# Moving a data-dependent branch from VectorE to GpSimd in a three-block attention and expert kernel

## The chip, the cores and the metric

The kernel runs on one core of a Trainium2 chip. The metric is the device time of one execution in microseconds (us). The engines are named as in the profile: PE (TensorE), DVE (VectorE), ACT (ScalarE), POOL (GpSimd) and SP (SyncE, which only issues transfers here).

## The reference, cut to what matters

The input x is 16 sequences of 64 rows of 256; each has a context of 256 rows. Three blocks follow each other, each on the LayerNorm of x and added to x.

1. Cross-attention to the context with 16 heads of 16. Its weights are a sparsemax of the scores, not a softmax:

```python
def sparsemax(x):
    x = x - jnp.max(x, axis=-1, keepdims=True)
    zs = -jnp.sort(-x, axis=-1)
    rho = jnp.arange(1, L + 1, dtype=x.dtype)
    cssv = jnp.cumsum(zs, axis=-1) - 1.0
    support = zs > cssv / rho
    k = jnp.maximum(jnp.sum(support, axis=-1, keepdims=True), 1)
    tau = jnp.take_along_axis(cssv, k - 1, axis=-1) / k
    return jnp.clip(x - tau, 0.0)
```

2. Self-attention in windows of 7 rows, with a softmax, on keys and values that pass a shared 16 x 16 matrix.
3. Eight experts (256 to 1024 and back, with an exact GELU); a router with a softmax sends each row to its two best.

All of it is in float32. Sparsemax needs for each row of scores a number u = -tau for which the sum of max(score + u, 0) over 256 scores is 1.

## The kernel before, in words

**Tiles and stages.** The 1024 rows are eight tiles of 128 rows (two sequences each). The first two blocks run as a software pipeline with four stages, F, M, B and C. F makes queries, keys, values and scores; M searches u for the 16 x 128 rows of scores of a tile; B turns u into weights and goes on to the logits of the windows and their exponential; C ends the second block and makes the router's logits. In a pass each engine works on tile t in F, t - 1 in M, t - 2 in B and t - 3 in C (`passes`, L944). So there is one pass with F alone, one with F and M, a first back pass with F, M and B, five full passes with all four, one with M, B and C, one with B and C and one with C alone. Behind them the rows are scattered into lists by expert, the experts run block by block, and the results are gathered and added.

**What sets the order.** The table ORDER (L51) gives for each engine the order of the steps of one pass, written out by hand. An engine runs its list strictly in order; between engines there are semaphores alone. A step that an engine has nothing to do for, such as F:stats on PE and ACT or C:logits on POOL, does nothing. Eight PSUM banks are shared by the steps (BANKS, L73), and a product waits until the bank's last content has been read.

**The search for u (M).** POOL makes a first guess from the statistics of the scores (`pool_start`, L837; steps F:start0 and F:start1, the last operation L855 writes u_it). Five rounds follow. In each, ACT sums eleven of the sixteen rows (L610, three groups called sums00 to sums02 in round 0) and DVE five (L740), and DVE takes a secant step (`dve_update`, L749). Round 0's update is L764 to L789.

**The flag.** After round 4 DVE tests whether a sum is still off by over 0.001 (`dve_general`, L791; the result is far, L799). In the next pass, where the tile is in B, PE multiplies far by ones to have the count of such rows on every partition (step B:flag, L399). DVE's step B:tau then does five things in a row: it copies the count out of PSUM as the integer flag (L803), loads it into a register (L806), branches (L807) over an exact search of 24 rounds (L808 to L835), raises the semaphore tau (L657), and waits for PE's transposition of u (L414), which waits for tau; then it copies uT (L661). The search is there for inputs whose secant steps don't converge.

**The steps around it.** On PE the list begins C:turn2 (L492), B:flag (L399), C:attend2 (L506), B:again0 (L409), B:tau (L414), B:weights0 (L422). attend2 needs ACT's copies of turn2's banks; again0 reuses the bank that attend2 filled, and so waits for ACT's copy o2T (L593, step C:attend2 on ACT). weights0 ends in the copies aT by ACT (L555) and DVE (L667); again1, weights1, queries (L358), attend (L437), proj and out (L340) follow. The LayerNorm of each stage is DVE's statistics (L308, L311), POOL's rstd (L317, L319) and DVE's L323: step F:stats and F:norm with LayerNorm 0, B:out and B:norm2 with 1, C:proj and C:norm3 with 2. On POOL, F:xb (L866) adds a bias to x for DVE's B:out, B:windows (L876, tile e) takes the row maximum off the window logits for ACT's exponential (L582), B:sum2 (L881) scales it, C:proj also copies x2 (L886), and C:router copies xn3 (L889).

**Transfers on POOL's queue.** `pool_first_experts` (L1143) issues three loads of expert weights ahead of the first back pass: wup and wdn of expert 0 and wup of expert 1. wdn of expert 1 comes in `pool_before_last` (L1201), as its buffer holds other things in the passes; the scatter of rows (L1198) follows on the same queue.

Of the kernel before, what the change touches and what calls it, by code (L numbers as in the profile page):

```python
# [20 lines left out]
ALU = mybir.AluOpType  # L21
# [28 lines left out]

ORDER = {  # L51
    "PE": """
        C:turn2 B:flag C:attend2 B:again0 F:stats B:tau B:weights0 F:norm B:again1 B:weights1 F:queries B:attend
        C:proj B:out F:keys B:norm2 C:router B:qkv F:scores0 F:scores1 B:latent B:windows F:scores2 C:logits F:scores3
        F:v0 F:v1""",
    "ACT": """
        C:turn2 F:stats C:attend2 M:sums00 M:sums01 B:weights0 M:sums02 F:norm M:sums10 B:weights1 M:sums11 M:sums12
        B:attend M:sums20 M:sums21 M:sums22 B:norm2 F:keys M:sums30 C:router B:qkv F:scores0 B:latent F:scores1
        M:sums31 M:sums32 F:scores2 F:scores3 B:exp2 M:sums40 M:sums41 M:sums42""",
    "DVE": """  # L60
        B:tau F:stats M:sums00 F:norm B:weights0 M:sums01 M:sums02 M:update0 B:weights1 F:queries M:sums10 M:sums11
        M:sums12 M:update1 M:sums20 C:proj B:out M:sums21 B:norm2 C:norm3 M:sums22 M:update2 B:qkv M:sums30 M:sums31
        M:sums32 B:latent F:start0 B:windows M:update3 C:logits M:sums40 B:sum2 F:start1 M:sums41 M:sums42 F:v0
        M:update4 M:general F:v1""",
    "POOL": """
        F:stats C:proj B:out C:router C:logits F:xb F:start0 B:windows B:sum2 F:start1""",
}
ORDER = {engine: [tuple(x.split(":")) for x in text.split()] for engine, text in ORDER.items()}
LAG = {"F": 0, "M": 1, "B": 2, "C": 3}
# [48 lines left out]
def program(nc, a, out):  # L118
    with ExitStack() as ctx:
        def sb(name, shape, dt=F32):  # L120
            return ctx.enter_context(nc.sbuf_tensor(name, shape, dt))
# [3 lines left out]
        def sem(name):  # L125
            if name not in sems:
                sems[name] = ctx.enter_context(nc.semaphore(name))
            return sems[name]
# [7 lines left out]
        def ps(name):  # L136
            return bank[WHERE[name][0]]

        def full(name, t):

            return sem(f"bank{WHERE[name][0]}_full"), fills_till(name, t)
# [4 lines left out]
        def emptied(name):  # L146
            return sem(f"bank{WHERE[name][0]}_free"), 1

        def read_out(name, t):

            return sem(f"bank{WHERE[name][0]}_free"), fills_till(name, t)
# [62 lines left out]
        off16 = sb("off16", [P, BT * NJ])  # L214
        far = sb("far", [P, 1])
        flag = sb("flag", [P, 1], U32)

        aT = sb("aT", [P, BT * G, KC, 2, P])
        oT = sb("oT", [P, KC, P])
# [123 lines left out]
        def parted(eng):  # L343

            eng.sem_inc(sem(f"parted_{eng.engine.name}"), 1)
# [306 lines left out]
                last.then_inc(*emptied(step))  # L652

        def dve_back(dve, step, t, n, i):
            if step == "tau":
                dve_general_run(dve, t, i)
                dve.sem_inc(sem("tau"), 1)  # L657
                dve.wait_ge(*full("uT", t))
                if after_first(t):
                    dve.wait_ge(*full("t7", t - 1))  # L660
                dve.tensor_copy(uT[:, :], ps("uT")[:, 0:P]).then_inc(*emptied("uT"))  # L661
# [68 lines left out]
        def dve_evals(dve, it, half, t, i):  # L730
# [10 lines left out]
                                                in1=zeros[:, :], op0=ALU.add, op1=ALU.max, accum_out=f_it[:, it, b, j:j + 1])  # L741
            last.then_inc(sem("sum_dve"), 1)

        u_rows = u_out[:, :, 0:BT * KC].rearrange("p g (b c) -> p b g c", c=KC)

        def by_group(x):
            return x.rearrange("p (b g c) -> p b g c", b=BT, c=KC)
# [50 lines left out]
            dve.wait_ge(*due("off_step", t, 2))  # L798
            dve.tensor_scalar(far[:, :], off[:, :], OFF_BY, 1.0, ALU.is_gt, ALU.mult).then_inc(sem("off_step"), 1)  # L799

        def dve_general_run(dve, t, i):
            dve.wait_ge(*full("fl", t))
            dve.tensor_copy(flag[:, :], ps("fl")[:, 0:1]).then_inc(*emptied("fl"))  # L803
            dve.wait_ge(*read_out("fl", t))
            parted(dve)
            rows_far = dve.value_load(flag[0:1, 0:1], min_val=0, max_val=P)  # L806
            with dve.If(rows_far > 0):  # L807
                u = u_it[:, EVALS, :, :].rearrange("p b j -> p (b j)")  # L808
                s = s_sb[i][:, :, :, :].rearrange("p b j k -> p (b j) k")
                jk = [junk[:, m // NJ, m % NJ, :] for m in range(ND)]  # L810
                gt = tmp[:, :, :].rearrange("p m j -> p (m j)")
                dve.tensor_tensor(gt[:, 0:BT * NJ], st[i][:, :, :, 1].rearrange("p b j -> p (b j)"), st[i][:, :, :, 4].rearrange("p b j -> p (b j)"), op=ALU.add)
                dve.drain()
                dve.tensor_scalar(u, gt[:, 0:BT * NJ], -0.5, 1.0 / LC, ALU.mult, ALU.add)
                dve.drain()
                with dve.Fori(0, NEWTON):
                    for j0 in range(0, BT * NJ, len(jk)):
                        js = range(j0, min(j0 + len(jk), BT * NJ))
                        for j in js:
                            dve.scalar_tensor_tensor(out=jk[j - j0], in0=s[:, j, :], scalar=u[:, j:j + 1], in1=zeros[:, :],  # L820
                                                     op0=ALU.add, op1=ALU.max, accum_out=gt[:, j:j + 1])
                        dve.drain()
                        for j in js:
                            dve.tensor_scalar(jk[j - j0], jk[j - j0], 0.0, 0.0, ALU.is_gt, ALU.add, accum_out=gt[:, 16 + j:17 + j])
                        dve.drain()
                    dve.tensor_scalar(gt[:, 32:48], gt[:, 16:32], 1.0, 1.0, ALU.max, ALU.mult)
                    dve.drain()
                    dve.reciprocal(gt[:, 48:64], gt[:, 32:48])
                    dve.drain()
                    dve.scalar_tensor_tensor(out=gt[:, 64:80], in0=gt[:, 0:16], scalar=-1.0, in1=gt[:, 48:64], op0=ALU.add, op1=ALU.mult)  # L830
                    dve.drain()
                    dve.tensor_tensor(u, u, gt[:, 64:80], op=ALU.subtract)
                    dve.drain()
                dve.tensor_copy(u_rows, by_group(u))
                dve.drain()  # L835

        def pool_start(pool, b, t, i):  # L837

# [27 lines left out]
                pool.tensor_tensor(xb[i][:, :], xin[i][:, :], bor[:, :], op=ALU.add).then_inc(sem("xb"), 1)  # L866

        def pool_back(pool, step, t, n, i):
            if step == "out":
                ln_rstd(pool, 1, t)  # L870
                if after_first(t):
                    pool.wait_ge(*read_out("pr", t - 1))
                pool.tensor_tensor(x1b[:, :], x1[:, :], bpr[:, :], op=ALU.add).then_inc(sem("x1b"), 1)
# [263 lines left out]
        def pool_up(pool, e, i):  # L1137
            pool.dma_start(wup[i][:, :, :], up_d[:, :, bass.ds(e, 1), :].rearrange("p c e f -> p c (e f)")).then_inc(sem(f"w_exp{i}"), 16)
# [4 lines left out]
        def pool_first_experts(pool):  # L1143
            parted(pool)
            pool_expert(pool, 0, 0)
            pool_up(pool, 1, 1)

        def pool_weights(pool):

# [51 lines left out]
        def pool_before_last(pool):  # L1201

            pool.wait_ge(*full("t7", T - 1))
            pool_down(pool, 1, 1)
            pool_scatter(pool, 0, end=EARLY)

        def pool_gather(pool):
# [167 lines left out]
```

## Time and profile before

| | us |
|---|---|
| median of 3 runs | 685.01 (684.55 to 687.54) |
| the profiled execution | 686.97 |
| its span, first to last instruction | 685.3 |
| busy in the span: PE, PE's weight loads | 495.2, 403.6 |
| busy: DVE, ACT, POOL | 370.8, 356.1, 172.8 |

The passes with all stages lie between 122 and 378 us, the experts between 508 and 657 us. An engine's busy time is the time of its instructions; idle time is put down to what ended it. All durations in the text are from the one profiled execution, which was 1.96 us over the median.

### The profile page before, as it was taken

To read this page: it belongs to the slowest core of one execution; us is meant where nothing else is said; L and a number is where in the kernel's file an instruction comes from. 1 tells how busy PE (TensorE), PEld (TensorE's weight loads), DVE (VectorE), ACT (ScalarE), POOL (GpSimd) and SP (SyncE) were. 2 spreads that over 40 slices of the span, in tenths; PEclk is the share of its full clock that TensorE was granted. 3 is DMA by queue.
4 is the path that set the end of the run, shared out by engine and by line. 5 is a ranking of instruction groups with operands and counts; after the bars stand their busy time and mean duration, and the time that the engine had idled before them with its cause. 6 is when DMAs were issued, how large, how long until landed. Compare 5 with 4: busy or idle time off the path is not lost.

```text
span 685.3 us, 13795 instructions
## 1 busy us (share of the span) xinstructions
PE 495.2 (72%) x4612; PEld 403.6 (59%) x4613; DVE 370.8 (54%) x1421; ACT 356.1 (52%) x1145; POOL 172.8 (25%) x300
## 2 busy tenths in 40 slices
PE   1844795898798797797797663765339999989930
PEld 0523574676576575565665552654229999879920
DVE  1456789589599599599599577136221011001113
ACT  0369787788788788788788766111012213111100
POOL 3121414124224124125125012013711000100035
PEclk9976698597697697697697796685559999989975
DMA  8010501000000000991000000001312554441114
GB/s 262 0 39 1 204 22 39 2 2 12 29 1 18 25 1 19 361 347 44 3 2 0 3 1 0 2 1 31 122 49 79 213 184 168 137 155 46 31 55 144
DMA packets 32880, 48.92 MB, mean 71 GB/s; under 512 B 3760, under 2 KB 25264, under 8 KB 32816
## 3 DMA queue, kind: packets, MB, share of 16 engines
q1 hardware_dynamic: 24048, 24.55, 11.1%
q0 software_dynamic: 5888, 20.97, 9.0%
q10 hardware_dynamic: 2880, 2.62, 1.2%
q8 instruction: 31, 0.51, 0.3%
q14 instruction: 33, 0.27, 0.1%
HBM read 29.92 MB, written 18.22 MB: 70 GB/s over the span
## 4 chain that ended last, share of the span: by engine, by line
PE 40%; DVE 22%; ACT 14%; POOL 11%; issue 8%; DMA 3%; SPq 1%; POOLq 0%; DVEq 0%; ACTq 0%
ACT junk L610 11%; PE bank L1086 10%; PE bank L1096 9%; DVE junk L740 5%; PE bank L437 4%; PE bank L409 4%; DVE st_scores L727 2%; POOL guess L851 2%; PE bank L422 2%; POOL scores L1212 2%; PE bank L358 2%; POOL e L876 2%; DVE q L619 2%; PE bank L506 1%; DVE aT L667 1%
## 5 line engine op out<-in xcount | busy, mean ns | idle before, releaser
L610 ACT ACTIVATE junk<-scores,u_it 128x256 bf16<-128x256 f32 x440 | 217.0, 500 | 20.4 <-POOL u_it L855 11.7
L740 DVE SCALAR_TENSOR_TENSOR junk<-scores,u_it,zeros 128x256 bf16<-128x256 f32 x200 | 88.7, 491 | 2.6 <-POOL u_it L855 2.6
L610 ACT ACTIVATION_READ_ACCUMULATOR junk<-scores,u_it 128x1 f32 x440 | 84.9, 193 | 0.0
L1102 ACT ACTIVATE scores<-bank 128x512 f32<-128x512 f32 x38 | 22.7, 597 | 113.4 <-PE bank L1086 113.4
L1086 PE MATMUL bank<-xn1T,wup 128*128 128x128 f32 x608 | 75.2, 285 | 5.9 <-issue 5.9
L1086 PEld LDWEIGHTS bank<-xn1T,wup 128*128 128x128 f32 x608 | 74.7, 201 | 7.6 <-issue 6.7
L1096 PE MATMUL bank<-wdn,scores 128*128 128x256 f32 x304 | 68.8, 379 | 0.0
L1096 PEld LDWEIGHTS bank<-wdn,scores 128*128 128x128 f32 x304 | 56.3, 190 | 6.9
L334 PE MATMUL bank<-ident,xn 128*128 128x128 f32 x88 | 20.2, 328 | 50.0 <-DVE xn L323 39.9
L376 PE MATMUL bank<-wv,ctxT 128*128 128x256 f32 x128 | 47.7, 551 | 8.6 <-ACT scores L547 8.5
L317 POOL TENSOR_SCALAR ve<-mv 128x1 f32<-128x1 f32 x24 | 5.7, 238 | 172.8 <-DVE mv L311 172.1
L376 PEld LDWEIGHTS bank<-wv,ctxT 128*128 128x128 f32 x128 | 36.2, 290 | 22.3 <-ACT scores L547 14.0
L727 DVE BATCH_NORM_STATS2 st_scores<-scores 128x6 f32<-128x256 f32 x128 | 43.3, 411 | 10.2 <-ACT scores L547 9.8
L1120 DVE COPY xn<-bank 128x256 f32<-128x256 f32 x19 | 8.1, 424 | 72.7 <-PE bank L1096 43.9
L334 PEld LDWEIGHTS bank<-ident,xn 128*128 128x128 f32 x88 | 11.0, 158 | 61.2 <-DVE xn L323 37.2
L1114 DVE COPY xn1T<-bank 128x256 f32<-128x256 f32 x20 | 8.5, 424 | 65.2 <-PE bank L334 65.2
L547 ACT ACTIVATE scores<-bank 128x512 f32<-128x512 f32 x64 | 34.2, 606 | 13.3 <-PE bank L390 13.3
L437 PE MATMUL bank<-aT,vz 128*32 128x64 f32 x1024 | 36.7, 227 | 3.3 <-DVE aT L667 3.2
L437 PEld LDWEIGHTS bank<-aT,vz 128*32 128x32 f32 x1024 | 35.5, 112 | 5.5 <-ACT aT L555 4.2
L422 PE MATMUL bank<-uT,wdn 32*128 32x256 f32 x256 | 31.0, 625 | 3.1 <-DVE uT L661 3.1
L366 PE MATMUL bank<-ctxT,wk 128*128 128x512 f32 x64 | 31.9, 647 | 0.0
L1212 POOL DMA_INDIRECT scores<-results,slot x16 | 15.3, 957 | 63.6 <-SPq L1171 59.1
(161 smaller groups left out, 902.6 us busy)
## 6 DMA issues: line engine op xcount, KB each, us to landing
wup<-in_upT POOLq DMA_DIRECT2D x8, 1024.0 KB, 5.6
wdn<-in_downT POOLq DMA_DIRECT2D x8, 1024.0 KB, 8.0
lists<-zeros SPq DMA_DIRECT2D x1, 8192.0 KB, 27.7
ctxT<-in_ctxT SPq DMA_DIRECT2D x8, 512.0 KB, 3.7
results<-zeros SPq DMA_DIRECT2D x1, 3968.0 KB, 39.0
xn<-lists SPq DMA_DIRECT2D x20, 128.0 KB, 2.1
results<-xn ACTq DMA_DIRECT2D x20, 128.0 KB, 1.8
xin<-in_x SPq DMA_DIRECT2D x8, 128.0 KB, 2.1
```

The lines of the kernel that those rows point to most:

```text
L334: last = nc.tensor.transpose(dst[:, c * P:(c + 1) * P], src[:, c * P:(c + 1) * P], ident[:, :])
L366: last = mm(ps(f"k{c}")[:, :], wk[:, kk, c * P:(c + 1) * P], ctxT[i][:, kk, :], start=(kk == 0), stop=(kk == KC - 1))
L376: last = mm(ps(step)[:, j * D:(j + 1) * D], ctxT[i][:, kk, m:m + P], wv[:, kk, :], start=(kk == 0), stop=(kk == KC - 1))
L422: last = mm(ps(f"t{b * G + g}")[:, c * LC:(c + 1) * LC].rearrange("p (k q) -> p k q", q=P), pick[32 * g:32 * g + 32, b * KC + c, :], uT[32 ...
L437: last = mm(ps("av")[32 * g:32 * g + 32, c * P + b * L:c * P + (b + 1) * L], vz[i][:, 2 * b + kk, par, c * P + 32 * g:c * P + 32 * g + 32] ...
L547: act.activation(flat(s_sb[i][:, b, 2 * g:2 * g + 2, :]), ps(f"s{m}")[:, :], ACT.Copy).then_inc(*emptied(f"s{m}"))
L610: last = act.activation(junk[:, b, j, :], s_sb[i][:, b, j, :], ACT.Relu, bias=u_it[:, it, b, j:j + 1], accum_out=f_it[:, it, b, j:j + 1])
L727: last = dve.bn_stats(out=st[i][:, b, j, :], in_=s_sb[i][:, b, j, :])
L740: last = dve.scalar_tensor_tensor(out=junk[:, b, j, :], in0=s_sb[i][:, b, j, :], scalar=u_it[:, it, b, j:j + 1], in1=zeros[:, :], op0=ALU. ...
L1086: last = mm(bank[f // 4][:, (f % 4) * P:(f % 4 + 1) * P], wup[i][:, kk, f * P:(f + 1) * P], xeT[:, kk, :], start=(kk == 0), stop=(kk == KC ...
L1096: last = mm(bank[2][:, 0:D], hT[:, f, :], wdn[i][:, f, :], start=(f == 0), stop=(f == FC - 1))
L1212: pool.indirect_dma_start(out=gathered[:, k, t, :], out_offset=None, in_=results, in_offset=bass.IndirectOffsetOnAxis(ap=slot[:, k, t:t + ...
```

## The change

Four things change. DVE keeps only the copy of the flag, as a step B:flag of its own at the head of its list. POOL gets a step B:flag at the head of its list: register load, branch, the exact search (written anew for POOL, with halving sums in place of accumulators) and the semaphore tau. The search on POOL needs 2 x 256 elements a partition of scratch, which lie in the buffer wup of expert 1, so that expert's wup is loaded in `pool_before_last`, ahead of its wdn. And the lists of all four engines are set anew. The two short pieces that are left out below (`general`, a tile of 64 columns, and the view `spare_rows` on wup) only declare storage.

```diff
 ORDER = {
     "PE": """
-        C:turn2 B:flag C:attend2 B:again0 F:stats B:tau B:weights0 F:norm B:again1 B:weights1 F:queries B:attend
-        C:proj B:out F:keys B:norm2 C:router B:qkv F:scores0 F:scores1 B:latent B:windows F:scores2 C:logits F:scores3
+        C:turn2 B:flag C:attend2 B:again0 B:tau B:weights0 F:stats F:norm B:again1 B:weights1 F:queries B:attend
+        C:proj B:out F:keys B:norm2 C:router B:qkv F:scores0 F:scores1 B:latent B:windows C:logits F:scores2 F:scores3
         F:v0 F:v1""",
     "ACT": """
-        C:turn2 F:stats C:attend2 M:sums00 M:sums01 B:weights0 M:sums02 F:norm M:sums10 B:weights1 M:sums11 M:sums12
-        B:attend M:sums20 M:sums21 M:sums22 B:norm2 F:keys M:sums30 C:router B:qkv F:scores0 B:latent F:scores1
+        F:stats C:turn2 M:sums00 C:attend2 M:sums01 M:sums02 B:weights0 F:norm M:sums10 B:weights1 M:sums11 M:sums12
+        B:attend M:sums20 M:sums21 M:sums22 B:norm2 F:keys M:sums30 C:router B:qkv F:scores0 F:scores1 B:latent
         M:sums31 M:sums32 F:scores2 F:scores3 B:exp2 M:sums40 M:sums41 M:sums42""",
     "DVE": """
-        B:tau F:stats M:sums00 F:norm B:weights0 M:sums01 M:sums02 M:update0 B:weights1 F:queries M:sums10 M:sums11
-        M:sums12 M:update1 M:sums20 C:proj B:out M:sums21 B:norm2 C:norm3 M:sums22 M:update2 B:qkv M:sums30 M:sums31
-        M:sums32 B:latent F:start0 B:windows M:update3 C:logits M:sums40 B:sum2 F:start1 M:sums41 M:sums42 F:v0
-        M:update4 M:general F:v1""",
+        B:flag M:sums00 M:sums01 M:sums02 F:stats B:tau F:norm B:weights0 M:update0 M:sums10 M:sums11 B:weights1
+        M:sums12 F:queries M:update1 M:sums20 C:proj B:out M:sums21 C:norm3 B:norm2 M:sums22 M:update2 B:qkv M:sums30
+        M:sums31 M:sums32 B:latent F:start0 B:windows C:logits M:update3 M:sums40 B:sum2 F:start1 M:sums41 M:sums42
+        F:v0 M:update4 M:general F:v1""",
     "POOL": """
-        F:stats C:proj B:out C:router C:logits F:xb F:start0 B:windows B:sum2 F:start1""",
+        B:flag F:stats C:proj F:xb B:out F:start0 C:router B:windows B:sum2 C:logits F:start1""",
 }
...
         def dve_back(dve, step, t, n, i):
+            if step == "flag":
+                dve_flag(dve, t)
             if step == "tau":
-                dve_general_run(dve, t, i)
-                dve.sem_inc(sem("tau"), 1)
                 dve.wait_ge(*full("uT", t))
...
-        def dve_general_run(dve, t, i):
+        def dve_flag(dve, t):
             dve.wait_ge(*full("fl", t))
+            if after_first(t):
+                dve.wait_ge(*due("tau", t - 1))
             dve.tensor_copy(flag[:, :], ps("fl")[:, 0:1]).then_inc(*emptied("fl"))
-            dve.wait_ge(*read_out("fl", t))
-            parted(dve)
-            rows_far = dve.value_load(flag[0:1, 0:1], min_val=0, max_val=P)
-            with dve.If(rows_far > 0):
...
+        def pool_general_run(pool, t, i):
+            pool.wait_ge(*read_out("fl", t))
+            pool.wait_ge(*due("update_step", t, level(EVALS - 1, LEVELS[-1] - 1)))
+            parted(pool)
+            rows_far = pool.value_load(flag[0:1, 0:1], min_val=0, max_val=P)
+            with pool.If(rows_far > 0):
...
+                with pool.Fori(0, NEWTON):
+                    for j in range(BT * NJ):
+                        pool.tensor_scalar(over0[:, 0, :], s[:, j, :], u[:, j:j + 1], 0.0, ALU.add, ALU.max)
+                        pool.drain()
+                        pool.tensor_scalar(over0[:, 1, :], over0[:, 0, :], 0.0, 1.0, ALU.is_gt, ALU.mult)
+                        pool.drain()
+                        half = LC // 2
+                        while half > 1:
+                            pool.tensor_tensor(over0[:, :, 0:half], over0[:, :, 0:half], over0[:, :, half:2 * half], op=ALU.add)
+                            pool.drain()
+                            half //= 2
+                        pool.tensor_tensor(both[:, :, j:j + 1], over0[:, :, 0:1], over0[:, :, 1:2], op=ALU.add)
+                        pool.drain()
...
+            pool.sem_inc(sem("tau"), 1)
...
         def pool_back(pool, step, t, n, i):
+            if step == "flag":
+                pool_general_run(pool, t, i)
...
         def pool_first_experts(pool):
             parted(pool)
             pool_expert(pool, 0, 0)
-            pool_up(pool, 1, 1)
...
             pool.wait_ge(*full("t7", T - 1))
-            pool_down(pool, 1, 1)
+            pool_expert(pool, 1, 1)
             pool_scatter(pool, 0, end=EARLY)
```

The search's body is one row after another, 16 rows by 10 operations, each with a drain behind it: about 340 instructions on POOL in each of eight places, where DVE's had about 85.

## Rows read from the trace of the kernel before

**Rows 1.** Windows, one full pass: length, busy us of the engines (instructions), clock, DMA.

```profile
225.40:276.50 51.10, 42.26 (x455) 32.18 (x455) 41.58 (x164) 40.11 (x137) 15.52 (x31) 0.77 0.08 23
```

**Rows 2.** Chain that ended last, one full pass: start, us, what ran.

```profile
224.68 0.17 DVE far L799
...
227.50 2.09 PE bank L409 x32
...
253.66 1.28 DVE q L619 x4
...
264.92 0.21 POOL u_it L855
265.13 1.87 POOL e L876
...
267.02 1.06 ACT e L582
...
275.79 0.16 DVE far L799
```

**Rows 3.** Timeline of DVE, start of that pass: start, us, instruction, [idle before].

```profile
225.56 0.15 DVE L803 CAST flag<-bank 128x1 uint32<-128x1 f32 x1
230.03 0.29 DVE L661 COPY uT<-bank 128x128 f32<-128x128 f32 x1 [4.32 <-PE bank L414]
```

**Rows 4.** Single lines: count, shortest/median/longest ns, first and last start in us.

```profile
L803 DVE CAST flag<-bank x8: 145/147/158, 75.4 to 427.7; 128x1 uint32<-128x1 f32 x8
...
L657 DVEq EVENT_SEMAPHORE  x8: 21/21/21, 77.2 to 428.8; - x8
...
L1154 POOLq TENSOR_LOAD <-blocks x6: 289/292/660, 501.0 to 592.6; - x6
```

**Rows 5.** Timeline of ACT, start of the same pass.

```profile
226.86 0.39 ACT L593 ACTIVATE o2T<-bank 128x256 f32<-128x256 f32 x1 [2.54 <-PE bank L506]
```

**Rows 6.** Timeline of POOL, the same pass.

```profile
225.37 0.20 POOL L855 TENSOR_TENSOR u_it<-guess 128x8 f32<-128x8 f32 x1 [0.18 <-POOL guess L854]
...
248.13 0.39 POOL L886 COPY x_all<-x 128x256 f32<-128x256 f32 x1
...
248.94 0.67 POOL L319 TENSOR_TENSOR rstd<-ve,nhalf 128x1 f32<-128x1 f32 x1
...
250.84 0.59 POOL L889 COPY x_all<-xn 128x256 f32<-128x256 f32 x1 [0.54 <-DVE xn L323]
251.39 0.74 POOL L866 TENSOR_TENSOR xb<-xin,bor 128x256 f32<-128x256 f32 x1
```

**Rows 7.** Timeline of DVE, middle of the same pass.

```profile
247.08 0.42 DVE L671 TENSOR_TENSOR x<-bank,xb 128x256 f32<-128x256 f32 x1
...
248.12 0.18 DVE L311 BATCH_NORM_AGGREGATE mv<-st 128x2 f32<-128x6 f32 x1 [0.16 <-DVE st L308]
...
251.46 0.70 DVE L770 SCALAR_TENSOR_TENSOR tmp<-f_it,tmp 128x16 f32<-128x16 f32 x1
```

**Rows 8.** Timeline of PE, the same pass.

```profile
245.16 1.03 PE L340 MATMUL bank<-wo,oT 128*128 128x256 f32 x4
...
251.41 2.94 PE L456 MATMUL bank<-xn2T,wqkv 128*128 128x128 f32 x24
```

**Rows 9.** Timelines of ACT, POOL and DVE, the first back pass, in order of time.

```profile
75.72 0.51 ACT L610 ACTIVATE junk<-scores,u_it 128x256 bf16<-128x256 f32 x1 [2.90 <-POOL u_it L855]
...
77.06 0.94 POOL L1141 DMA_DIRECT2D wdn<-in_downT  x1
...
79.67 1.06 ACT L555 ACTIVATE aT<-bank 128x512 f32<-128x512 f32 x2
...
80.28 1.28 DVE L667 TENSOR_SCALAR aT<-bank 128x512 f32<-128x512 f32 x2
```

**Rows 10.** Timeline of POOL, the first scatter after the last load.

```profile
478.88 1.07 POOL L1198 DMA_INDIRECT lists<-x_all,list_slot  x1 [1.91 <-DVE list_slot L1024]
```

**Rows 11.** DMA issues: engine, count, KB each, median us to landing.

```profile
xn<-lists SPq DMA_DIRECT2D x20, 128.0 KB, 2.1
```

More of the change, by code:

```diff
@@ L216, in program @@
         flag = sb("flag", [P, 1], U32)
+        general = sb("general", [P, 64])
         aT = sb("aT", [P, BT * G, KC, 2, P])
@@ L742, in dve_evals @@
             last.then_inc(sem("sum_dve"), 1)
+        spare_rows = wup[1][:, 0, 0:2 * LC].rearrange("p (a k) -> p a k", a=2)
         u_rows = u_out[:, :, 0:BT * KC].rearrange("p g (b c) -> p b g c", c=KC)
@@ L799, in dve_general @@
             dve.tensor_scalar(far[:, :], off[:, :], OFF_BY, 1.0, ALU.is_gt, ALU.mult).then_inc(sem("off_step"), 1)
-        def dve_general_run(dve, t, i):
+        over0 = spare_rows
+        def dve_flag(dve, t):
             dve.wait_ge(*full("fl", t))
+            if after_first(t):
+                dve.wait_ge(*due("tau", t - 1))
             dve.tensor_copy(flag[:, :], ps("fl")[:, 0:1]).then_inc(*emptied("fl"))
-            dve.wait_ge(*read_out("fl", t))
-            parted(dve)
-            rows_far = dve.value_load(flag[0:1, 0:1], min_val=0, max_val=P)
-            with dve.If(rows_far > 0):
+        def pool_general_run(pool, t, i):
[4 more added lines that the diff above has]
+            with pool.If(rows_far > 0):
@@ L808, in dve_general_run @@
                 u = u_it[:, EVALS, :, :].rearrange("p b j -> p (b j)")
                 s = s_sb[i][:, :, :, :].rearrange("p b j k -> p (b j) k")
[L810 to L833, printed above, removed]
@@ L834, in dve_general_run @@
-                dve.tensor_copy(u_rows, by_group(u))
-                dve.drain()
+                gt = general[:, :]
+                both = gt[:, 0:32].rearrange("p (a j) -> p a j", a=2)
+                pool.tensor_tensor(gt[:, 0:BT * NJ], st[i][:, :, :, 1].rearrange("p b j -> p (b j)"), st[i][:, :, :, 4].rearrange("p b j -> p (b j)"), op=ALU.add)
+                pool.drain()
+                pool.tensor_scalar(u, gt[:, 0:BT * NJ], -0.5, 1.0 / LC, ALU.mult, ALU.add)
+                pool.drain()
@@ new lines, in pool_general_run @@
+                with pool.Fori(0, NEWTON):
[7 more added lines that the diff above has]
+                            pool.tensor_tensor(over0[:, :, 0:half], over0[:, :, 0:half], over0[:, :, half:2 * half], op=ALU.add)
+                            pool.drain()
+                            half //= 2
+                        pool.tensor_tensor(both[:, :, j:j + 1], over0[:, :, 0:1], over0[:, :, 1:2], op=ALU.add)
+                        pool.drain()
+                    pool.tensor_scalar(gt[:, 32:48], gt[:, 16:32], 1.0, 1.0, ALU.max, ALU.mult)
+                    pool.tensor_scalar(gt[:, 0:16], gt[:, 0:16], 1.0, 1.0, ALU.subtract, ALU.mult)
+                    pool.drain()
+                    pool.tensor_tensor(gt[:, 32:48], gt[:, 32:48], nhalf[:, 0:1].to_broadcast([P, 16]), op=ALU.pow)
+                    pool.drain()
+                    pool.tensor_tensor(gt[:, 48:64], gt[:, 32:48], gt[:, 32:48], op=ALU.mult)
+                    pool.drain()
+                    pool.tensor_tensor(gt[:, 48:64], gt[:, 0:16], gt[:, 48:64], op=ALU.mult)
+                    pool.drain()
+                    pool.tensor_tensor(u, u, gt[:, 48:64], op=ALU.subtract)
+                    pool.drain()
@@ L837, in pool_start @@
+                pool.tensor_copy(u_rows, by_group(u))
+                pool.drain()
+            pool.sem_inc(sem("tau"), 1)
         def pool_start(pool, b, t, i):
```

## The prediction

> **What bounds the kernel now.** I read the windows first. In a full pass (one that works on four tiles at once: F, M, B and C) PE is busy 42.3 of 51.1 us, DVE 41.6 and ACT 40.1 [rows 1]: no engine fills it, so a chain across engines sets its length. The chain that ended last gives that chain for one pass, from one far (L799, 224.68) to the next (275.79), 51.11 us [rows 2]. From far it goes over the flag's product and attend2 on PE, o2T on ACT, again0 on PE at 227.50, the weights and attend, the third pair of sums, then q at 253.66 (L619, behind the qkv product), the latent and window steps, start0 on GpSimd, e at 265.13 (L876), the exponential on ACT at 267.02, the last sums, update4 and far. The reader should see that it crosses GpSimd at start0 and e, and that e starts at 265.13, in the moment start0's last step ends (264.92 + 0.21).
>
> The third view is DVE's timeline where the pass begins: the flag is copied by 225.71, then DVE idles 4.32 us until the copy of uT at 230.03, released by PE's transposition [rows 3]. It looks like the price of the branch. It isn't: register load, compare and semaphore were through 0.95 us behind the copy in the last back pass (428.8 against 427.7 + 0.15) and 1.65 us in the first (77.2 against 75.4 + 0.15) [rows 4], while PE gets to the transposition only behind again0, at 227.50 + 2.09 = 229.59 [rows 2]. So the branch has 2.2 to 2.9 us of slack, and DVE waits for PE.
>
> **The change, step by step.**
>
> *The branch on GpSimd.* Eight branches leave DVE, eight stand on GpSimd ahead of its LayerNorm step. GpSimd's register load took 0.29 us, 0.66 at most [rows 4], like DVE's sequence; I take 1 to 1.7 us behind the flag's copy, so 226.7 to 227.4, against 229.59 plus the delay below. It costs nothing: again0 covers it, and with that cover gone all of it would be paid. What queues behind it on GpSimd is rstd of F, which needs DVE's mean at about 228.5 first and is wanted by DVE only behind uT. Unknown is how long a jump over some 340 instructions takes, against some 85 on DVE. Its bounds: nothing, and one transfer before the engine goes on, 2.1 us by a load of 128 KB [rows 11]. Both ends stay under 229.6 in a full pass.
>
> The Trainium skill (Runtime: NRT & Kernel Launch, Instruction fetch mechanics) says that instructions come in blocks of 256, that only two blocks are held, and that a taken branch to outside them waits for a fetch. That speaks against this change: 340 instructions pass a block's end for certain. By that rule, with the load's 2.1 us as an estimate of a fetch, the sum below would be 2.1 higher, all of it from the first back pass, where no again0 covers the branch.
>
> *DVE's first five sums* fill its 4.32 us. Good for DVE, but update0 needs ACT's eleven rows too and now stands behind weights0 in DVE's list: ACT, not DVE, gives its time.
>
> *ACT's first four sums move ahead of o2T.* o2T starts at 226.86 after 2.54 us of idleness [rows 5]. The first guess u_it is there at 225.57 [rows 6]; four rows at 0.49 (eight took 75.72 to 79.67 [rows 9]) end at 227.6, so o2T and again0 slip by 0.75 us. Of this some 0.6 reaches attend and the out product (DVE's aT no longer waits for xn). It is absorbed there: the product ended at 246.19 [rows 8], and DVE took it only at 247.08 [rows 7], 0.9 later; with its five sums done early DVE gets there no later than now. In the pass with M but no F, DVE isn't behind in that way, and the 0.75 stays.
>
> *xb moves ahead of B:out on GpSimd.* Now x_all is copied by 248.52, the mean of B:out is ready at 248.30 [rows 7], and rstd ends at 249.61 [rows 6]. In the new order xb (0.74 us) comes between, and xb itself waits for nothing by then: rstd ends at about 250.4, 0.8 later. Behind it wait norm2 on DVE, its transposition on PE, xn2T on ACT and qkv. L619 has little slack: two thirds of qkv's 2.94 us from 251.41 [rows 8] end at 253.37, and DVE is free at 253.66. Bounds 0 and 0.84; I take 0.65, as the product is the later of the two once it slips by more than 0.2 us. A small gain comes back: xb ran from 251.39 [rows 6] against update2, whose L770 took 0.70 us [rows 7].
>
> *The router's copy moves behind start0.* It ran 0.59 us at 250.84, off the chain [rows 6]; now it stands between start0 and e, and e started when start0 ended [rows 2]. Bounds 0.39 (the copy of x_all, same size [rows 6]) and 0.59; I take 0.45, near the copy that collides with nothing. It goes on through the exponential, which waits for e, to the last sums and far.
>
> *Edits at nothing.* PE's logits product ahead of scores2 waits for a bank that DVE's window step frees either way; scores2 slips behind it, and ACT has the wait for e to copy both. Without that cover the slip of one product, about 1 us, would be paid. klT behind scores1 is covered by DVE's vz step, which windows waits for as well. norm3 ahead of norm2 on DVE is covered by the rstd that norm2 waits for. F:stats on PE and ACT does nothing.
>
> *The load of wup for expert 1* leaves the start of the first back pass (where the two others end at 78.0 [rows 9]) and goes to the end, ahead of the scatter. There GpSimd waited 1.91 us for the slots [rows 10], more than the issue of a load (0.94 us [rows 9]): nothing, at most 0.3.
>
> *The first back pass* has no C and so no again0 behind an o2T. ACT's eleven rows now run ahead of its two aT copies: 75.72 + 11 × 0.49 + 1.06 = 82.2, where DVE's aT at 80.28 + 1.28 = 81.56 let again1 go [rows 9]. That is 0.6 us. If the branch comes at 79.5 instead of 77.2, behind the loads, it is 1.0.
>
> **The sum.** Five full passes at 0.65 + 0.45 = 1.1 give 5.5, the first back pass 0.6, the pass without F 0.75, the last two nothing: 6.9 us more. The profiled execution took 686.97 (span 685.3), so 693.8 for it; it stood 1.96 over the median of 685.01, and for the median this is **691.9**.
>
> **Rivals.**
> *Late branch.* If tau comes later than 4.6 us behind the flag's copy (230.34, the end of again0 with its delay), PE waits. Two fetches in a row (2 × 2.1) with 0.95 make 5.15, so 0.55 in each of the seven later passes and 4.2 in the first: 8 us more, 700. Against it: the DVE branch never took 2 us [rows 4]. By the Trainium skill's rule (Runtime: NRT & Kernel Launch, Instruction fetch mechanics) one fetch gives 694.0, two give this rival.
> *GpSimd waits anyway (faster).* If the mean of B:out is ready later than xb's end (249.35) and the maximum later than the router's copy, both moves are free; then the collision with update2 (0.55 us) is gained, and so is aT's wait for xn (0.2): 5 × 0.75 = 3.75 less, 681.3. For it: GpSimd is busy only 15.5 of 51.1 us [rows 1], and DVE's list is rearranged as well. Against it: the mean was there 1.05 us before xb would end. The point is that mean's time, 249.35.
> *Half of it is absorbed (no change).* Either xb or the copy shows, not both, and other waits take up the rest: 1 to 3 us, 686 to 688.
> *The search runs.* 24 × 16 × 10 operations at 0.20 us or more [rows 6] are 770 us a tile. The sums are the same, so the flag stays zero.
>
> **How the numbers follow.** Chances: forecast 0.46 (its own range, from the bounds of xb and the copy and from o2T's 0.75 absorbed or not, 688.5 to 696), late branch 0.12, faster 0.19, no change 0.22, search 0.01. The range 681 to 698 leaves out the lower half of the faster case and the upper part of the late branch, under 2 in 10. Half a per cent, 3.4 us, is about what a measurement of this kernel can tell from no change: faster (under 681.6) 0.19, same 0.22, slower (over 688.4) 0.59.
>
> **What would show it.** Right: passes of about 52.2 us; o2T at the end of four sums; rstd of B:out behind xb; e behind the router's copy; DVE's wait before uT still ended by PE. Wrong: passes of 51.1 or less; PE's transposition released by GpSimd (then the late branch); rstd of B:out starting with idle time behind xb (then xb was free); q (L619) no later against far than 29.0 us.

## The result and the profile after

The changed kernel took 699.55 us (median of four runs, 698.35 to 700.13) beside 686.08 for the kernel before on the same chip: a ratio of 1.0194, 95% interval 1.0164 to 1.0225. It is slower, as forecast, but by 13.5 us and not by 6.9, and it lies 1.55 us above the range. The profiled execution took 699.77 us with a span of 698.1, against 685.3 before.

The windows come first, one for each of four passes, cut at far as in [rows 1]: the first with B, a full one, the full one that starts at the fifth far, and the one without F. Columns are as there.

```profile
74.20:127.30 53.10, 34.56 (x381) 26.36 (x381) 39.60 (x157) 39.39 (x135) 15.52 (x28) 0.84 0.18 66
...
231.60:283.40 51.80, 39.88 (x455) 30.82 (x455) 41.27 (x163) 40.07 (x137) 15.18 (x30) 0.80 0.08 24
283.40:337.70 54.30, 40.17 (x455) 31.03 (x455) 41.37 (x163) 40.07 (x137) 15.11 (x30) 0.78 0.66 222
...
389.40:438.80 49.40, 27.91 (x383) 23.35 (x384) 34.35 (x135) 33.66 (x124) 7.62 (x13) 0.71 0.01 2
```

The far-to-far lengths before were 47.5, 51.1, 51.1 and 47.8 us. So the ordinary full pass lost 0.7 us where 1.1 was forecast, the first pass with B 5.6 (forecast 0.6), the one from the fifth far 3.2, the one without F 1.6 (forecast 0.75). Start and tail are the same to 0.3 us. Two passes stand out, and the chain that ended last shows why. First pass with B:

```profile
77.07 0.05 POOLq L817
77.12 5.39 issue
82.52 0.03 POOLq L852
82.54 0.04 issue
82.59 0.49 PE bank L415
83.10 0.30 DVE uT L662
```

L817 is the branch on GpSimd's sequencer, L852 the semaphore behind the search, L415 PE's transposition. The 5.39 us carry no work: the flag is zero, the search is jumped over, and the engine does nothing until it is at L852. PE's transposition starts 0.07 us behind that. The same, in the pass from the fifth far:

```profile
285.77 0.04 POOLq L817
285.82 5.67 issue
291.49 0.03 POOLq L852
291.51 0.04 issue
291.56 0.49 PE bank L415
```

All eight jumps, branch to semaphore: 5.4, 2.6, 2.6, 2.6, 5.7, 2.8, 2.6 and 2.6 us. DVE's jump over its search took 0.2 to 0.6 in the kernel before. What else went on in a long jump and in a short one shows in the windows over them (the last two columns are the DMA share and GB/s):

```profile
285.50:291.60 6.10, 2.74 (x56) 2.23 (x48) 1.47 (x8) 4.58 (x19) 0.00 (x0) 0.50 1.08 376
...
77.00:82.60 5.60, 0.01 (x1) 0.01 (x1) 0.95 (x6) 3.87 (x16) 0.63 (x1) 0.66 0.88 323
233.00:236.00 3.00, 2.17 (x63) 1.96 (x58) 2.12 (x10) 3.00 (x13) 0.00 (x0) 0.50 0.03 8
```

The two long ones ran beside the loads of expert 0 (issued at 75.73) and SP's zero fill of the lists (at 279.41); the short one beside next to nothing. Now the ordinary full pass, its chain, for [rows 2]; far stood at 231.55:

```profile
234.54 0.27 ACT o2T L594
...
235.06 2.09 PE bank L410 x32
237.15 0.42 PE bank L415
...
260.85 1.37 DVE q L620 x4
...
272.00 0.20 POOL u_it L872
...
272.32 0.42 POOL x_all L908
272.74 1.87 POOL e L895
274.63 1.06 ACT e L583
```

Here the jump ended at 235.9, with again0 running to 237.15: covered. o2T starts at 234.44 in ACT's timeline, 2.9 us behind far instead of 2.2. The router's copy (L908) stands between start0 and e. GpSimd's timeline in the middle of that pass, for [rows 6], shows xb in front of rstd:

```profile
255.03 0.90 POOL L883 TENSOR_TENSOR xb<-xin,bor 128x256 f32<-128x256 f32 x1
256.01 0.25 POOL L318 TENSOR_SCALAR ve<-mv 128x1 f32<-128x1 f32 x1
256.35 0.61 POOL L320 TENSOR_TENSOR rstd<-ve,nhalf 128x1 f32<-128x1 f32 x1
```

B:out's mean was there at 254.84, rstd began its first step at 256.01, when xb had ended. Yet q came 29.3 us behind far, only 0.3 later than before, where xb alone was put at 0.65. That is taken up below.

### The profile page after: what moved, and what is told of

It is laid out like the page before. It is cut to its first block, busy times and chain, and to the rows that moved or that the text cites. A ratio compares the mean times of both kernels' runs of the same rounds, so it can differ in the third digit from the quotient of the medians.

```text
span 698.1 us, 13802 instructions
## 1 busy us (share of the span) xinstructions
PE 481.4 (69%) x4612; PEld 395.5 (57%) x4613; DVE 369.5 (53%) x1421; ACT 356.1 (51%) x1145; POOL 170.1 (24%) x300
## 4 chain that ended last, share of the span: by engine, by line
PE 39%; DVE 18%; POOL 15%; ACT 12%; issue 11%; DMA 3%; SPq 1%; POOLq 1%; DVEq 0%; ACTq 0%
PE bank L1105 10%; PE bank L1115 9%; ACT junk L611 8%; PE bank L423 4%; PE bank L410 4%; POOL guess L868 3%; DVE junk L741 3%; PE bank L457 3%; DVE st_scores L728 2%; PE bank L438 2%; POOL scores L1230 2%; POOL e L895 2%; DVE q L620 2%; PE bank L335 1%; POOL rstd L320 1%
## 5 line engine op out<-in xcount | busy, mean ns | idle before, releaser
L741 DVE SCALAR_TENSOR_TENSOR junk<-scores,u_it,zeros 128x256 bf16<-128x256 f32 x200 | 92.3, 509 | 4.1 <-POOL u_it L872 3.9
L377 PE MATMUL bank<-wv,ctxT 128*128 128x256 f32 x128 | 41.7, 496 | 13.5 <-ACT scores L548 13.5
L377 PEld LDWEIGHTS bank<-wv,ctxT 128*128 128x128 f32 x128 | 32.2, 258 | 24.9 <-ACT scores L548 18.6
L556 ACT ACTIVATE aT<-bank 128x512 f32<-128x512 f32 x32 | 17.4, 594 | 37.7 <-PE bank L423 37.7
L668 DVE TENSOR_SCALAR aT<-bank 128x512 f32<-128x512 f32 x32 | 20.6, 685 | 28.9 <-PE bank L423 28.9
L423 PE MATMUL bank<-uT,wdn 32*128 32x256 f32 x256 | 32.4, 649 | 3.1 <-DVE uT L662 3.1
```

What stands on the lines that cost most here:

```text
L377: last = mm(ps(step)[:, j * D:(j + 1) * D], ctxT[i][:, kk, m:m + P], wv[:, kk, :], start=(kk == 0), stop=(kk == KC - 1))
L423: last = mm(ps(f"t{b * G + g}")[:, c * LC:(c + 1) * LC].rearrange("p (k q) -> p k q", q=P), pick[32 * g:32 * g + 32, b * KC + c, :], uT[32 ...
L741: last = dve.scalar_tensor_tensor(out=junk[:, b, j, :], in0=s_sb[i][:, b, j, :], scalar=u_it[:, it, b, j:j + 1], in1=zeros[:, :], op0=ALU. ...
```

## The experiments

Times of the experiments stand beside 685.1 us for the kernel before, the changed kernel's beside 686.08; amounts in us that compare two kernels are differences of ratios times 685, unless passes are named. Pass lengths are differences between the starts of far in one profiled execution; pass 1 is the first with B, 2 to 6 the full ones, 7 the one without F.

| kernel | us | ratio to before (95%) | passes 1 to 7, us | jumps, us |
|---|---|---|---|---|
| before | 685.1 | | 47.5, 51.6, 51.1, 51.1, 51.1, 51.2, 47.8 | 0.2 to 0.6 |
| after | 699.55 | 1.0164 to 1.0225 | 53.1, 52.5, 51.8, 51.8, 54.3, 51.7, 49.4 | 2.6 to 2.8, twice 5.4 to 5.7 |
| e1 branch alone | 696.43 | 1.0148 to 1.0181 | 53.5, 49.9, 51.1, 51.3, 54.1, 51.4, 50.4 | 2.5 to 2.8, twice 5.4 to 5.8 |
| e2 lists alone | 691.94 | 1.0049 to 1.0116 | 50.1, 51.3, 52.1, 51.8, 51.7, 51.7, 49.4 | 0.2 to 0.6 |
| e3 short search | 691.58 | 1.0059 to 1.0137 | 48.4, 51.6, 51.2, 52.5, 51.8, 51.8, 49.4 | 0.1 to 0.5 |
| e4 long search | 698.58 | 1.0157 to 1.0208 | 53.4, 51.5, 51.3, 52.4, 54.5, 51.8, 49.5 | 2.5 to 2.9, twice 5.4 to 5.6 |
| e5 transfers behind | 696.81 | 1.0126 to 1.0196 | 52.3, 51.6, 51.3, 52.4, 51.7, 52.0, 49.4 | 2.4 to 2.9 |
| e6 short, old lists | 684.95 | 0.9974 to 1.0023 | 47.7, 51.6, 51.1, 51.1, 50.9, 51.1, 47.5 | 0.2 to 0.4 |
| e7 short, old GpSimd list | 687.79 | 1.0014 to 1.0053 | 47.6, 50.5, 50.6, 50.9, 50.9, 51.3, 51.1 | 0.2 to 0.5 |
| e8 windows first | 681.02 | 0.9919 to 0.9966 | 47.1, 50.6, 49.6, 50.2, 50.5, 49.3, 49.3 | 0.2 to 0.6 |
| e9 xb behind | 686.87 | 1.0002 to 1.0045 | 47.9, 51.0, 50.9, 50.9, 51.2, 51.4, 50.8 | 0.1 to 0.4 |
| e10 router early | 688.38 | 1.0009 to 1.0060 | 47.7, 51.3, 51.4, 51.5, 51.3, 51.6, 49.3 | 0.1 to 0.5 |
| e11 both | 680.87 | 0.9898 to 0.9953 | 47.2, 51.1, 49.3, 50.5, 50.5, 49.4, 49.3 | 0.2 to 0.4 |
| e12 update3 first | 710.25 | 1.0320 to 1.0396 | 50.7, 52.7, 54.6, 54.2, 54.5, 54.5, 51.3 | 0.2 to 0.6 |
| e13 loads behind out | 693.68 | 1.0083 to 1.0174 | 49.5, 51.4, 51.3, 52.4, 51.7, 52.0, 49.4 | 2.6 to 2.8 |
| e14 fill at sixth | 697.92 | 1.0136 to 1.0215 | 52.9, 52.4, 51.7, 51.9, 51.6, 54.3, 49.3 | 2.5 to 2.8; first 5.4, sixth 5.7 |

**Which half costs: e1, e2.** e1 has the branch on GpSimd with the lists of before; e2 the new lists with the branch on DVE.

```diff
 e1  DVE   - B:tau F:stats M:sums00        + B:flag B:tau F:stats M:sums00
     POOL  - F:stats C:proj B:out C:router + B:flag F:stats C:proj B:out C:router
 e2  POOL  - B:flag F:stats C:proj         + F:stats C:proj
     dve_back, step "flag": - dve_flag(dve, t)  + dve_general_run(dve, t, i); dve.sem_inc(sem("tau"), 1)
```

> GpSimd takes the branch and the search, but all four engines keep the lists of before (the flag's copy at the head of DVE's list with B:tau right behind it, the branch at the head of GpSimd's). Theory J, the jump: GpSimd takes 2.6 or about 5.5 us from the compare to the next instruction, and this is paid only where PE gets to the transposition sooner. So the first back pass is 5 to 5.5 us longer, a full pass with a 2.6 us jump is as before (51.1), one with a long jump 2 to 3 us longer: 691 to 694 us. Rival L, the lists: most of the 13 us comes from the new lists and the jump shows in the first back pass alone, for less: 686 to 689 us.

> The new lists on all engines, but the branch and the search stay on DVE, at the place of its step B:flag. Theory J: only the lists' cost is left, 0.7 us in each of five full passes (51.8 us a pass) and about 1.6 in the pass without F, so 690 to 692 us, and no wait of PE for the flag. Rival L: nearly all of the loss, 696 us or more. If the lists cost nothing by themselves and only fit the late branch: 685 to 687 us.

The branch alone costs 11.3 us (0.0165 × 685), the lists alone 5.6, both together 13.3. So the branch, which the forecast had at nothing, is the larger part, and the two share something: e1 loses in passes 1 and 5, where its jumps took 5.4 and 5.8 us, and 2.6 us in pass 7, which theory J didn't have; its 696.43 is above J's 691 to 694. e2 isn't quite the lists alone. In its first pass DVE's branch ends 2.6 us behind far, its five sums and the statistics stand behind it, and the copy of uT that weights0 waits for starts only 5.6 us behind far; the pass takes 50.1 us, against 48.4 in e3 below, where the same lists have a short branch on GpSimd.

**What of the branch costs: e3, e4, e6.** e3 is the changed kernel with a search over one row instead of sixteen (fifteen of the sixteen rows of the exact search are left out); e4 has the rows written twice; e6 does the whole search with four rows to an instruction, some 110 in all, with the lists of before.

```diff
 e3  - for j in range(BT * NJ):   + for j in range(1):
 e4  - for j in range(BT * NJ):   + for j in 2 * list(range(BT * NJ)):
 e6  - for j in range(BT * NJ):   + for j in range(0, BT * NJ, 4):   (over [P, 4, LC], u broadcast), lists of e1
```

> The changed kernel, with a search that handles one row of scores in place of sixteen (so the search, which does not run with these inputs, leaves out fifteen rows): some 40 instructions to jump over in place of 340. Theory J: the jump falls to under 1 us in most passes, PE never waits for tau, and 7 to 8 us of the 13 go: 691 to 693 us. If the time behind the branch is GpSimd's own and not the length of the jump: 698 to 700 us, and 2.6 us from compare to semaphore as in the changed kernel.

> The changed kernel with the sixteen rows written twice in the search's round (it does not run with these inputs): some 660 instructions to jump over. If only the target's block is fetched, the jump takes 2.6 us or 5.5 as before, with at most a different share of the two: 698 to 703 us. If everything that is jumped over has to stream through, it takes 5.2 us or more in each pass, PE waits some 2 us in six more passes: 708 to 716 us.

> The branch on GpSimd with the lists of before, and a whole search that handles four rows in one instruction, so that some 110 instructions lie behind the branch in place of 340. If the length of the jump is all that the branch costs on GpSimd: jumps under 0.6 us, no wait of PE for tau, passes of 51.1 us and 684 to 687 us, the same as before. If GpSimd's branch costs something else too, or 110 are still too many: a wait of PE in the first back pass, 688 to 696 us.

With some 110 instructions or fewer to jump over, the jump takes 0.1 to 0.5 us, and the branch on GpSimd costs nothing that shows (e6 equals before, e3 is within 1.1 us of e2). With some 340 it takes 2.6, with some 660 no more. So the price isn't proportional to the length: it is paid once, when the target is far enough. Where between 110 and 340 it begins was not measured, nor a body of this length on DVE. The Trainium skill (Runtime: NRT & Kernel Launch, Instruction fetch mechanics) says: "A taken branch whose target isn't in the current 2-page window forces a DMA fetch of the target page before execution can continue". These runs agree, with 2.4 to 2.9 us for a jump beside idle DMA queues. By the same section of the Trainium skill a block has 256 instructions and two blocks are held, so that the jumps of e3 and e6 would often stay within them. Their 0.1 to 0.5 us agree.

**What makes two jumps long: e5, e13, e14.** e5 takes the transfers away from both jumps: the loads of expert 0 go behind the first branch, the zero fill behind the fifth tau. e13 puts the loads behind step out of that pass instead. e14 is the changed kernel with the fill started at the sixth far.

```diff
 e5   pool_back, "flag": + if t == 0: pool_first_experts(pool)     passes(...): - before_back=pool_first_experts
      sp, ahead of the fill: + sp.wait_ge(*due("tau", 4))
 e13  as e5, but pool_first_experts behind x1b in pool_back, "out"
 e14  sp, ahead of the fill: + sp.wait_ge(*due("off_step", 5, 3))
```

> The changed kernel with the two transfers that lie beside a long jump moved behind it: the loads of expert 0 behind the first branch on GpSimd's queue, the zero fill of the lists on SP's behind the fifth tau. Theory D: a jump takes 2.6 us because its target has to be fetched, and 5.4 to 5.7 where other transfers fill the DMA engines at that moment. Then all eight jumps take 2.5 to 2.9 us, the first back pass is 2.8 us shorter and the fifth jump's pass 2.5: 693 to 695.5 us. Rival P: the two long jumps are long because of where they lie in the code (two fetches in a row). Then they stay at 5.4 to 5.7 us and the time at 698 to 701 us.

> The changed kernel, with the loads of expert 0 behind GpSimd's step out of the first pass with B and the zero fill behind the fifth tau, so that neither a transfer nor the issue of one stands between the first pass's branch and its LayerNorm. Theory D (transfers under way make the jump long, and a long jump is all that the first and the fifth pass lose to the branch): all eight jumps 2.4 to 2.9 us, the first pass with B 48.4 to 49.5 us (48.4 with the short search), the fifth 51.7, 692 to 694 us. Rival P (the first pass loses by the jump whatever its length, as PE has no attend2 there to hide it): first pass 50.5 to 52.5 us, 695 to 697 us.

> The changed kernel, with the zero fill of the lists started at the sixth far instead of ahead of the fifth pass. Theory D: the fifth jump falls to 2.4 to 2.9 us and its pass from 54.3 to 51.7, the sixth jump grows from 2.8 to 5.4 to 5.8 us and its pass from 51.7 to 54 to 54.5, and the first jump stays at 5.4; 699 to 700.5 us. Rival W (it is which pass of the program it is that matters, not what is under way): the fifth jump stays at 5.4 to 5.8 us and the sixth at 2.6 to 2.8.

In e5 all jumps are short and pass 5 is back at 51.7, but pass 1 stays at 52.3 and the time, 696.81, above the range of theory D. That run had a flaw of its own: the trace shows GpSimd issuing the loads from 80.41 to 82.31, and LayerNorm's ve, which DVE's xn waits for, behind them at 82.39. e13 has no such thing, and its chain of pass 1 shows the plain price of a short jump there:

```profile
75.34 0.05 POOLq L817
75.39 2.64 issue
78.04 0.03 POOLq L852
78.06 0.04 issue
78.11 0.49 PE bank L415
```

Pass 1 takes 49.5 us and the kernel 693.68. Against the changed kernel pass 1 is 3.6 us shorter and pass 5 2.6; by the ratios, 1.0194 and 1.0129, 4.5 us are gone from the whole (6.9 by the sums of the passes). That is about what the two transfers cost by lengthening two jumps. e14 moves the length with the transfer. Its chain at the sixth far, and the windows over its fifth and its sixth jump:

```profile
336.38 0.04 POOLq L817
336.42 5.72 issue
342.14 0.03 POOLq L852
342.17 0.04 issue
342.21 0.49 PE bank L415
```

```profile
284.00:287.00 3.00, 1.37 (x42) 1.24 (x35) 2.04 (x10) 3.00 (x13) 0.00 (x0) 0.79 0.01 3
336.00:342.20 6.20, 2.09 (x32) 1.83 (x32) 1.65 (x8) 4.75 (x20) 0.00 (x0) 0.58 1.04 347
```

```profile
q14 instruction: 1, 0.01, 0.3%
...
q14 instruction: 1, 0.01, 0.9%
```

In the fourth jump the packet started at 234.23, 0.9 us behind the branch, in the fifth at 289.96, 4.1 us behind it; the semaphore followed 1.6 and 1.5 us later. It is the same in all 48 jumps over 340 or 660 instructions (after, e1, e4, e5, e13, e14): the last packet ahead of the semaphore starts 0.9 to 1.2 us behind the branch in the short ones and 3.6 to 4.2 in the eight long ones, and from there to the semaphore it is 1.5 to 1.8 us in both. In seven of the short ones another packet lies 0.3 to 0.5 us behind the branch. The trace doesn't name the engine that a packet is for, but the jumps over 110 instructions or fewer on GpSimd, 48 in six kernels, have none. So a long jump has one packet that started late, and not two fetches in a row (rival P).

**What the lists cost: e7, e9, e10.** All have the whole search in some 110 instructions and the new lists of PE, ACT and DVE. They differ in GpSimd's list: e7 has that of before behind the flag, e9 adds only the late router copy (and logits), e10 only the early xb (and the late logits).

```diff
 e7   B:flag F:stats C:proj B:out C:router C:logits F:xb F:start0 B:windows B:sum2 F:start1
 e9   B:flag F:stats C:proj B:out F:xb F:start0 C:router B:windows B:sum2 C:logits F:start1
 e10  B:flag F:stats C:proj F:xb B:out C:router F:start0 B:windows B:sum2 C:logits F:start1
```

> The same short search with the new lists on PE, ACT and DVE, but GpSimd's list of before behind the flag (xb behind B:out and the router's copy, the router's copy ahead of start0). If the two moves on GpSimd are what the new lists cost in a full pass: full passes back at 51.1 us, 0.7 less each, with 0.9 in the first back pass and 1.6 in the pass without F left: 686.5 to 689 us. If it is ACT's four sums ahead of o2T: full passes stay at 51.8 us, 690 to 693 us.

> The whole search in about 110 instructions and the new lists of PE, ACT and DVE, as in the kernel with GpSimd's list of before (687.8 us); of GpSimd's new list only the late router copy (behind start0, ahead of e) and the late logits are kept, xb stands behind out again. Theory T (each of the two displaced copies is paid at its own duration in the five full passes): router costs 5 x 0.38 to 0.45 us, so 689.7 to 690.3 us, e at far + 40.8 to 41.2 and q at far + 28.7 to 29.1. Rival C (the two cover one another): within 1 us of 687.8, or the whole 691.6 of the short search with all the new lists. The pass without F takes 47.5 to 48 us where PE's granted clock over it is 0.73 or more and 49 to 51 where it is 0.71 or less.

> As the run beside it, but xb ahead of out as in the new list, and the router copy right behind out again. Theory T: xb costs 5 x 0.32 us in the five full passes, so 689.1 to 689.7 us, q at far + 29.2 to 29.4 and e at far + 40.3 to 40.8. Rival C: within 1 us of 687.8, or 691.6. Where T holds, this run's and its neighbour's losses against 687.8 add up to about the 3.8 us by which the short search with all the new lists stands above it.

By the medians alone e9 and e10 seem to cost next to nothing each, and rival C to hold; both came out below the ranges of theory T. The full passes say otherwise, in one profile of each kernel. Means of the five: e6 51.16, e7 50.84, e9 51.08, e10 51.42, e3 (both) 51.78. So xb costs 0.58, the router's copy 0.24, both 0.94: they nearly add up and neither covers the other, which is theory T with other sizes. In the full pass from the fourth far q stands at far + 28.9 (e6), 28.8 (e7), 28.6 (e9) and 29.3 (e10), and ACT's exponential of e 13.4, 13.3, 13.6 and 13.3 behind q. The medians can't show it: their intervals reach 1.3 to 2.7 us to either side, and the rest of the kernel differs. Pass 7 takes 51.1 and 50.8 us in e7 and e9, but 49.3 and 49.4 in e10 and e3, and from the last far to the end e7 took 261.1 us and e9 256.7. Matmuls of attend in that pass, in e6 and then in e7 (count, shortest/median/longest ns, first and last start):

```profile
L438 PE MATMUL bank<-aT,vz x128: 217/219/244, 392.2 to 396.4; 128*32 128x64 f32 x128
```

```profile
L438 PE MATMUL bank<-aT,vz x128: 218/314/316, 390.4 to 396.4; 128*32 128x64 f32 x128
```

and the windows over them, the third column from the end being the granted clock:

```profile
394.00:398.00 4.00, 4.00 (x87) 3.75 (x83) 2.60 (x16) 2.48 (x12) 0.00 (x0) 1.00 0.01 4
```

```profile
391.10:395.10 4.00, 4.00 (x86) 4.00 (x84) 1.46 (x10) 2.26 (x10) 0.00 (x0) 0.56 0.01 2
```

In e6 attend ran at 2.4 GHz, in e7 mostly at 1.2, and took 6.2 us instead of 4.4. Ahead of it PE had started again0 3.5 us behind far in e7 and 2.6 in e6. That is one profile of each kernel; what lets the clock rise late was not tried.

**A better version: e8, e11, e12.** No part of the change that was run makes the kernel shorter, but the chain of [rows 2] does point to something: e stands behind start0. e8 is the kernel before with windows ahead of start0 on DVE and GpSimd; e11 adds e6's branch; e12 is e8 with update3 also ahead of start0 on DVE.

```diff
 e8   DVE  - B:latent F:start0 B:windows M:update3  + B:latent B:windows F:start0 M:update3
      POOL - F:xb F:start0 B:windows B:sum2         + F:xb B:windows F:start0 B:sum2
 e12  DVE  + B:latent B:windows M:update3 F:start0
```

> The kernel before with one move on DVE and GpSimd: B:windows ahead of F:start0, so that e no longer waits behind the 4 us of start0. If start0 is on the chain between the windows and the exponential, e starts 2 to 2.7 us sooner in each of five full passes, until ACT's copies of the last scores are the later: 672 to 679 us. If something else is late in its place (start0 then gives DVE and GpSimd the same work behind e): 683 to 686 us.

> The lists of before with windows ahead of start0 on DVE and GpSimd (681.0 us with the branch on DVE), the branch and the whole search of about 110 instructions on GpSimd. Theory S (a jump to code that is near costs nothing): 680 to 682 us. Rival H (with the end of the pass nearer, the hand-over from DVE by GpSimd to PE shows): 683 to 684.5 us, 0.3 to 0.5 us in each of seven passes, and PE waits at the transposition for GpSimd's queue.

> The kernel before with windows ahead of start0 on DVE and GpSimd, and on DVE also update3 ahead of start0. Theory U (update3 behind start0's statistics is what holds the fifth sums): 676 to 679 us. Rival G (GpSimd's a behind start0 and start0's own guesses hold the end of the pass): 680 to 683 us, no gain over 681.0; with start0 later, ACT's first sums may wait, and then up to 686.

e8 is 0.6% shorter than the kernel before, though it gained less than expected: e starts 37.4 us behind far instead of 40.5, but a (step sum2) now waits on GpSimd for start0's guesses to end. e12 shows that this is the place, by making it worse:

```profile
222.21 2.72 DVE st_scores L727 x8
225.00 0.45 POOL guess L847
...
229.20 0.20 POOL u_it L855
229.40 1.87 POOL a L881
231.27 0.29 issue
231.56 3.61 PE bank L492 x16
```

With start0's statistics behind update3, its guesses begin at 225.00, and a, turn2 and the next pass hang behind them: 25 us lost. Neither theory's number had that. e11 equals e8: a short jump on GpSimd is free there too, and brings nothing.

## Why the prediction was wrong

**The step that failed** is "It costs nothing: again0 covers it", with its bounds "nothing, and one transfer before the engine goes on, 2.1 us". A jump beside an idle DMA took 2.4 to 2.9 us, above the upper bound, and two of eight took 5.4 to 5.7. The bound came from the median of 20 loads in the experts' part [rows 11]; that the loads of expert 0 and the zero fill run beside two of the jumps was in the trace of before, and the bound left it out. On top of the lists the branch costs 6.6 us of the 13.3 (after against e3): 4.5 in the two long jumps (after against e13) and 2.1 in the short ones (e13 against e3, whose intervals overlap), 1.1 of these in pass 1, where no again0 covers even a short one. The sum of the seven passes says the same within 1.3 us (364.6 against 356.7).

**The cover** was read rightly where it was claimed. In the full passes with a short jump tau comes before again0 ends (235.9 against 237.15), and the four such passes of the changed kernel take 207.8 us together, against 207.1 with the short search of e3.

**The first pass with B** was put at 0.6, or 1.0 with a branch that ends 5.0 us behind far (79.5). With the short search it lost 0.9, with tau 3.1 us behind far (e3); with a short jump 2.0, tau 4.6 behind (e13); with the long one 5.6, tau 8.3 behind. So not only the length of the jump was wrong here: the 1.0 has more of a late branch covered than the runs show, as from e13 to the changed kernel the pass grew by 3.6 us for a tau 3.7 later.

**o2T** slipped by 0.7 us as forecast (0.75), and full passes absorbed it, as forecast. They did better: the new lists of PE, ACT and DVE by themselves gained 0.3 us in a full pass (e7 against e6, one profile each), which the prediction had at nothing. Which of their edits gives it was not tried.

**xb and the router's copy** were in the right places and of about the right size: 0.65 and 0.45 forecast, 0.6 and 0.2 to 0.4 measured. With the 0.3 gained, a full pass lost 0.7, not 1.1. The sign named against xb's step, q no later than far + 29.0, did not come, but only by 0.3.

**The pass without F** was put at 0.75. It lost 1.6 in the changed kernel. Of this 0.9 stands at again0 already (3.5 us behind far instead of 2.6), which is o2T's slip with nothing to absorb it, as forecast; where the rest arises stays open. The larger losses of e1 and e7, 2.6 and 3.3 us, have attend at 1.2 GHz in them (5.6 and 6.2 us instead of 4.4).

**The load for expert 1** cost nothing in the tail, as forecast: 259.3 us from the last far to the end, 259.4 before.

So the lists came to 5.6 to 6.7 us (e2, e3), where 6.9 was forecast for everything. That is near in part by luck: by e3's passes a full pass lost 0.6 where 1.1 was put, and the pass without F twice its 0.75. The agreement of the late branch's 700 with the measured 699.55 is no credit to that rival: it put 0.55 into each of seven passes and 4.2 into the first, and six of those passes pay next to nothing. Its lever, tau behind what else PE waits for, was right, and holds in passes 1 and 5; its two fetches in a row were not, as each long jump has one packet that started late. By the Trainium skill's rule with one fetch the prediction gave 694.0, all of the addition in pass 1. The kernel with the transfers out of the way came to 693.68 (e13), which is near in part by luck: its pass 1 is 2.0 us above before, where that sum has 2.7, its full passes 0.5 and not 1.1, its pass without F 1.6 and not 0.75.

## What to carry to other kernels

Cost a branch by the distance of its target, at the place where it stands: here a jump over 110 instructions took 0.1 to 0.5 us, over 340 or 660 took 2.4 to 2.9, and 5.4 to 5.7 while a large transfer ran. Before a branch moves, look for what the DMA engines do at each of its executions, and keep the body that is jumped over small (e6: the same search in a third of the instructions, no cost; the search doesn't run with these inputs, so its own time isn't known). Where two moved instructions are priced, compare passes and not only medians: here changes in other passes, partly of the clock, hid what two moves cost in five.

## What the runs showed that was not expected

The jump's length depended on traffic that has nothing to do with the branch: 2.6 us at a DMA share of 0.03, 5.4 at 0.88 and 5.7 at 1.04 to 1.08. In the long ones the packet on the instruction queue started some 3 us later than in the short ones and then took no longer. That queue, q14, carried 48 packets in the changed kernel, 33 before, and 30 to 35 in kernels with a short search.

The granted clock made 1.8 us in one stage of one pass: attend's 128 matmuls took 219 ns each (median) at 2.4 GHz in e6 and 314 in e7, mostly at 1.2.
